# Cross-attention with layer norm: the last unit split by halves of the queries, from weighing to stores

**Profile.** The page is one execution under the profiler, slowest core; times in us unless marked ns, Lnnn a source line. Parts: engine busy times, 40 slices in busy tenths (PEclk is TensorE's granted clock), DMA queues, the critical chain, the costliest instruction groups (busy, mean ns, idle before and its releaser), DMA issues.

```text
span 65.8 us, 1263 instructions; the slowest of 8 cores (64.2 to 65.8 us)
## 1 busy us (share of the span) xinstructions
PE 51.5 (78%) x387; PEld 40.7 (62%) x387; DVE 52.0 (79%) x111; ACT 44.1 (67%) x92; POOL 37.6 (57%) x58
## 2 busy tenths in 40 slices
PE   2950659998996999996899799999999999960000
PEld 2710559797995689595469579498695885640000
DVE  3679097729999999999999969969799598988400
ACT  5980396578479499999499999996966792320000
POOL 4788339569999404994001999157183498757000
PEclk9999955559999999999999999999999999999965
DMA  0877999899940000000000000000200102213320
GB/s 0 189 97 247 304 321 280 262 304 294 77 56 0 10 0 0 0 0 0 5 5 0 0 10 0 0 5 0 80 0 30 60 0 80 80 55 106 105 80 12
DMA packets 3772, 5.19 MB, mean 79 GB/s; under 512 B 432, under 2 KB 2224, under 8 KB 3760
## 3 DMA queue, kind: packets, MB, share of 16 engines
q1 hardware_dynamic: 3760, 5.05, 29.2%
HBM read 4.00 MB, written 1.05 MB: 77 GB/s over the span
## 4 chain that ended last, share of the span: by engine, by line
PE 42%; DVE 27%; DMA 9%; issue 6%; ACT 5%; SPq 2%; POOL 1%; DVEq 0%; POOLq 0%; ACTq 0%
PE sc L911 10%; PE p_w L937 9%; DMA wq_in<-wq 9%; DVE row_max L652 7%; DVE q_lo L618 6%; PE sc L842 5%; PE p_q L813 4%; DVE x_lo L600 4%; PE p_v L953 4%; PE p_q L953 3%; PE p_v L797 3%; DVE q_max L748 2%; DVE neg_max L664 2%; PE sc L878 2%; ACT probs L519 2%
## 5 line engine op out<-in xcount | busy, mean ns | idle before, releaser
L320 POOL TENSOR_TENSOR k_hi<-kT_hi,head_rows 64x512 fp32r<-64x512 f32 x7 | 7.7, 1105 | 11.5 <-PE sc L911 9.1
L652 DVE TENSOR_REDUCE row_max<-sc 128x16 f32<-128x1024 f32 x8 | 9.8, 1224 | 2.7 <-PE sc L842 2.6
L320 POOL TENSOR_TENSOR k_lo<-kT_lo,head_rows 64x512 fp32r<-64x512 f32 x8 | 8.9, 1117 | 1.6 <-DVE kT_lo L610 1.1
L519 ACT ACTIVATE probs<-sc 128x512 f32<-128x512 f32 x16 | 9.1, 594 | 0.8 <-PE sc L911 0.5
L509 ACT ACTIVATE q_max<-sc 64x256 fp32r<-64x256 f32 x16 | 6.1, 379 | 3.5 <-PE sc L878 3.4
L842 PEld LDWEIGHTS sc<-k_hi,q_mask 128*128 128x128 f32 x32 | 5.1, 223 | 2.8 <-issue 2.6
L911 PE MATMUL sc<-q_mask,k_hi 128*128 128x256 f32 x32 | 6.7, 292 | 0.0
L842 PE MATMUL sc<-k_hi,q_mask 128*128 128x256 f32 x32 | 6.5, 339 | 0.1
L366 POOL TENSOR_TENSOR rstd<-var_eps,neg_half 128x1 f32<-128x1 f32 x6 | 3.3, 551 | 5.8 <-DVE var_eps L702 5.6
L911 PE MATMUL sc<-q_max,k_lo 128*128 128x256 f32 x32 | 6.4, 283 | 0.0
L911 PE MATMUL sc<-q_lo,k_hi 128*128 128x256 f32 x32 | 6.4, 283 | 0.0
(11 more groups left out here) (98 smaller groups left out, 132.9 us busy)
## 6 DMA issues: line engine op xcount, KB each, us to landing
xT<-x_t SPq DMA_DIRECT2D x4, 256.0 KB, 5.9
x_in<-x SPq DMA_DIRECT2D x4, 256.0 KB, 6.3
out<-y SPq DMA_DIRECT2D x8, 128.0 KB, 2.0
cT<-ctx_t SPq DMA_DIRECT2D x2, 128.0 KB, 4.5
wk_sb<-wk SPq DMA_DIRECT2D x1, 256.0 KB, 5.4
wq_in<-wq SPq DMA_DIRECT2D x1, 256.0 KB, 6.1
wv_sb<-wv SPq DMA_DIRECT2D x1, 256.0 KB, 6.4
wo_sb<-wo SPq DMA_DIRECT2D x1, 256.0 KB, 7.1
```

Of the source, the lines that this page charges most:

```text
L320: return pool.tensor_tensor(to, kT[r, :, b % PB, :].bitcast(F32).unsqueeze(2).to_broadcast([r.stop - r.start, NG, HH, BK]), head_rows[r, : ...
L519: last = act.activation(probs[u % 2][:, half * 2:half * 2 + 2, :], sc[u % 2][:, half, :].rearrange("p (c s) -> p c s", c=2), ACT.Exp, scal ...
L652: dve.tensor_reduce(row_max[u % 2][:, kb, :], sc[u % 2][:, :, :].rearrange("p h (r c) -> p (h r) c", c=BK), AX.X, ALU.max).then_inc(s_max_ ...
```

**Old kernel.**

| what | us |
|---|---|
| time, median of 3 runs (range) | 67.62 (67.11 to 68.13) |
| the profiled execution: its own time / span | 67.8 / 65.8 |
| spans of the 8 cores | 64.2 to 65.8 |
| busy PE / DVE / ACT / POOL | 51.5 / 52.0 / 44.1 / 37.6 |
| weighing of the last unit, 16 matmuls on PE, from / to | 54.47 / 55.53 |
| reciprocal on ACT, from / to | 55.60 / 56.44 |
| last instruction of DVE ends | 61.58 |

**Task.**

```python
def reference(q, k, v, wq, wk, wv, wo, gamma, beta, mask):   # q = x, k = v = ctx_1024
    B, S, D, H = 32, 256, 256, 16; HD = 16
    qs = (q @ wq).reshape(B, S, H, HD).transpose(0, 2, 1, 3)
    ks = (k @ wk).reshape(B, S, H, HD).transpose(0, 2, 1, 3)
    vs = (v @ wv).reshape(B, S, H, HD).transpose(0, 2, 1, 3)
    scores = jnp.einsum('bhqd,bhkd->bhqk', qs, ks) / jnp.sqrt(HD)
    scores = jnp.where(mask[:, None], -jnp.inf, scores)
    attn = jnp.einsum('bhqk,bhkd->bhqd', jax.nn.softmax(scores), vs)
    out = attn.transpose(0, 2, 1, 3).reshape(B, S, D) @ wo + q
    mu = out.mean(-1, keepdims=True)
    var = ((out - mu) ** 2).mean(-1, keepdims=True)
    return (out - mu) / jnp.sqrt(var + 1e-5) * gamma + beta
```

**Modification.** The last unit has its own functions. Its weighing writes queries 0 to 127 into `p_w[1]` and queries 128 to 255 into `p_w[0]`, by matmuls of 128 columns instead of 256, and signals each half. Reciprocal and quotients go half by half. On DVE the scaling of tile 4 now stands ahead of the last quotients. Statistics, variance and power go tile by tile, and on DVE each of the last two tiles is centred and scaled in turn.

```diff
--- before.py
+++ after.py
@@ -141,6 +141,10 @@
         def out_bank(b, t):
 
             return sc[UNITS % 2][:, t, 0:D] if b == B - 1 else p_out[t][:, 0:D]
+
+        def last_weighed(t):
+
+            return p_w[(UNITS - 1 + t) % 2]
 
         def z_of(b, t):
 
@@ -408,10 +412,11 @@
                         affine(*divmod(n - 1, QT))
                 affine(*divmod(EARLY[-1], QT))
 
-                pool.wait_ge(s_var, TILES)
-                pool.tensor_tensor(rstd[1][:, :], var_eps[1][:, :], neg_half[:, :].to_broadcast([P, QT]),
-                                   ALU.pow).then_inc(s_rstd, QT)
-                pool.wait_ge(s_rstd, TILES)
+                for t in range(QT):
+                    pool.wait_ge(s_var, LAST + t + 1)
+                    pool.tensor_tensor(rstd[1][:, t:t + 1], var_eps[1][:, t:t + 1], neg_half[:, :],
+                                       ALU.pow).then_inc(s_rstd, 1)
+                    pool.wait_ge(s_rstd, LAST + t + 1)
 
             take_way(pool, rest)
 
@@ -529,6 +534,15 @@
                     act.activation(guess[u % 2][:, :], p_w[u % 2][:, 0:S], ACT.Ln).then_inc(s_log, 1)
                     act.wait_ge(s_log, u + 1)
                     act.activation(guess[u % 2][:, :], guess[u % 2][:, :], ACT.Exp, scale=-1.0).then_inc(s_guess, 1)
+
+                def last_guess(t):
+
+                    u, cols = UNITS - 1, slice(t * P, (t + 1) * P)
+                    act.wait_ge(s_weighed, (u + 1) * blocks + t)
+                    act.wait_ge(s_attn, u - 1)
+                    act.activation(guess[u % 2][:, cols], last_weighed(t)[:, cols], ACT.Ln).then_inc(s_log, 1)
+                    act.wait_ge(s_log, u + 1 + t)
+                    act.activation(guess[u % 2][:, cols], guess[u % 2][:, cols], ACT.Exp, scale=-1.0).then_inc(s_guess, 1)
 
                 def normalise(b, t):
                     m, i = b % 2, EARLY.index(b * QT + t) + 1
@@ -569,7 +583,11 @@
                         copy_v(blocks, 0, 1)
                     if u < UNITS - 1:
                         normalise_of(u - 1)
-                    guess_recip(u)
+                    if u < UNITS - 1:
+                        guess_recip(u)
+                    else:
+                        for t in range(QT):
+                            last_guess(t)
                     if u in COPY_AT:
                         copy_q(COPY_AT[u], 1)
                 normalise(*divmod(EARLY[-1], QT))
@@ -665,7 +683,7 @@
                                       top.rearrange("p (h q r) -> p q h r", h=2, q=QT),
                                       -BIG / 2, -1.0, ALU.max, ALU.mult).then_inc(s_neg_max, 1)
 
-                def quotients(u, parts=1):
+                def quotients(u):
 
                     b, g = divmod(u, NG)
                     dve.wait_ge(s_guess, u + 1)
@@ -677,10 +695,21 @@
                     dve.wait_ge(s_rough, u + 1)
                     if b >= 2:
                         dve.wait_ge(s_out_mm, QT * (b - 1))
-                    for n in range(parts):
-                        cols = slice(n * S // parts, (n + 1) * S // parts)
-                        dve.scalar_tensor_tensor(attn[b % 2][:, g, cols], miss[:, cols], 2.0, rough[:, cols],
-                                                 ALU.subtract, ALU.mult).then_inc(s_attn, 1)
+                    dve.scalar_tensor_tensor(attn[b % 2][:, g, :], miss[:, :], 2.0, rough[:, :],
+                                             ALU.subtract, ALU.mult).then_inc(s_attn, 1)
+
+                def last_quotients(t):
+
+                    u, cols = UNITS - 1, slice(t * P, (t + 1) * P)
+                    b, g = divmod(u, NG)
+                    dve.wait_ge(s_guess, u + 1 + t)
+                    dve.wait_ge(s_attn, u + t)
+                    dve.tensor_tensor(miss[:, cols], last_weighed(t)[:, cols], guess[u % 2][:, cols], ALU.mult)
+                    dve.scalar_tensor_tensor(rough[:, cols], last_weighed(t)[:, S + t * P:S + (t + 1) * P], -1.0,
+                                             guess[u % 2][:, cols], ALU.mult, ALU.mult).then_inc(s_rough, 1)
+                    dve.wait_ge(s_rough, u + 1 + t)
+                    dve.scalar_tensor_tensor(attn[b % 2][:, g, cols], miss[:, cols], 2.0, rough[:, cols],
+                                             ALU.subtract, ALU.mult).then_inc(s_attn, 1)
 
                 def residual(b, t):
 
@@ -702,17 +731,15 @@
                     dve.tensor_scalar(var_eps[m][:, t:t + 1], moments[m][:, t, 1:2], EPS, None,
                                       ALU.add).then_inc(s_var, 1)
 
-                def last_moments():
-
-                    for t in range(QT):
-                        dve.wait_ge(s_out_mm, LAST + t + 1)
-                        dve.bn_stats(stats[1][:, t, :], z_of(B - 1, t)).then_inc(s_stats, 1)
-                    for t in range(QT):
-                        dve.wait_ge(s_stats, LAST + t + 1)
-                        dve.bn_aggr(moments[1][:, t, :], stats[1][:, t, :]).then_inc(s_moments, 1)
-                    dve.wait_ge(s_moments, TILES)
-                    dve.wait_ge(s_rstd, LAST)
-                    dve.tensor_scalar(var_eps[1][:, :], moments[1][:, :, 1], EPS, None, ALU.add).then_inc(s_var, QT)
+                def last_moments(t):
+
+                    dve.wait_ge(s_out_mm, LAST + t + 1)
+                    dve.bn_stats(stats[1][:, t, :], z_of(B - 1, t)).then_inc(s_stats, 1)
+                    dve.wait_ge(s_stats, LAST + t + 1)
+                    dve.bn_aggr(moments[1][:, t, :], stats[1][:, t, :]).then_inc(s_moments, 1)
+                    dve.wait_ge(s_moments, LAST + t + 1)
+                    dve.wait_ge(s_rstd, LAST - QT + t + 1)
+                    dve.tensor_scalar(var_eps[1][:, t:t + 1], moments[1][:, t, 1:2], EPS, None, ALU.add).then_inc(s_var, 1)
 
                 def centre(b, t):
                     m = b % 2
@@ -755,12 +782,13 @@
                         if at == u:
                             residual(b, t)
                 centre(*divmod(LATE[0], QT))
-                quotients(UNITS - 1, QT)
                 scale(*divmod(LATE[0], QT))
-                last_moments()
+                for t in range(QT):
+                    last_quotients(t)
+                for t in range(QT):
+                    last_moments(t)
                 for t in range(QT):
                     centre(B - 1, t)
-                for t in range(QT):
                     scale(B - 1, t)
 
             take_way(dve, rest)
@@ -940,6 +968,24 @@
                                              stop=(kb == blocks - 1), skip_group_check=True)
                     last.then_inc(s_weighed, 1)
 
+                def last_weigh(kb):
+
+                    u = UNITS - 1
+                    b, g = divmod(u, NG)
+                    pe.wait_ge(s_exp, u * blocks + kb + 1)
+                    for t in range(QT):
+                        if kb == 0:
+                            pe.wait_ge(s_attn, u - 1 + t)
+                        cols = slice(t * P, (t + 1) * P)
+                        for n in range(2):
+                            for c in range(PG):
+                                last = pe.matmul(last_weighed(t)[c * PQ:(c + 1) * PQ, n * S + t * P:n * S + (t + 1) * P],
+                                                 v_pair[:, kb, b, g * PG + c, :] if n else ones_pair[:, :],
+                                                 probs[u % 2][:, c, cols], start=(kb == 0 and n == 0),
+                                                 stop=(kb == blocks - 1), skip_group_check=True)
+                        if kb == blocks - 1 or t == QT - 1:
+                            last.then_inc(s_weighed, 1)
+
                 def out_project(b, t):
                     pe.wait_ge(s_wo, 16)
                     if b == 0:
@@ -989,10 +1035,11 @@
                             out_project(b, t)
                     if u + 1 < UNITS:
                         turn_max(u + 1)
-                    weigh(u, 0)
+                    weigh_of = last_weigh if u == UNITS - 1 else lambda kb: weigh(u, kb)
+                    weigh_of(0)
                     for kb in range(1, blocks):
                         scores(u, kb)
-                        weigh(u, kb)
+                        weigh_of(kb)
                     if u + 2 < UNITS:
                         max_scores(u + 2)
                     elif u + 2 == UNITS:
```

**Forecast.** The prediction took a serial tail after the last unit's exponentials to bound the kernel; delayed quotients and repeated small steps, less a hidden wait, put the last store 0.5 later: 67.6 + 0.5 = 68.1 us, range 67.4 to 68.7.

**Effect.** New time over old: 1.020, so slower.

The changed kernel took 68.61 us (median of 4 runs, 68.55 to 68.73), beside 67.38 us for the kernel before in the same session (67.11 to 68.13, 4 runs): a ratio of 1.020, with a 95% interval of 1.014 to 1.026. Timed again (6 runs beside 11 of before) it gave 1.014 (1.007 to 1.021). It is slower, by 1.2 us in the first timing and 0.9 in the second; whether by 2% the intervals leave open. Ratios leave out the executions in which the cores of one die ran longer at a lower granted clock, as some did here, while medians and ranges in us count all.

A forecast was written before the change was run, and what follows sets the result against it.

The forecast's parts named there:

- An earlier reciprocal finds DVE occupied: Last unit: first reciprocal about 0.5 us sooner, but DVE busy until 56.54 centring an earlier tile, so no earlier quotients.
- The scaling put ahead delays the quotients by 0.5: DVE, before the last quotients: the earlier tile's 0.48 us scaling needs POOL's power, so runs from 56.55 to 57.0.
- The quotients by halves take 1.5 us (57.0 to 58.5): DVE: half 0 ends at 57.8 (before 57.5), half 1 at 58.5 (before 57.75); two half-width products 0.49, one full 0.42.
- The statistics and the end by tiles cost little: DVE's end: statistics begin at 58.6 instead of 58.34; second tile leaves at about 62.05 instead of 61.58.
- small steps done twice: DVE's statistics, taken tile by tile, need their small steps twice: about 0.3 us more.
- hidden wait: DVE's end: the 0.19 us wait for the power is won, hiding behind the second tile.
- The first tile leaves as before: End of the tail: the first of the last two tiles leaves at about 61.15, as before.
- The rival, half-width matmuls that take as long as full ones: PE's weighing: 32 matmuls take 2.1 us instead of 1.06, giving 69.0 us; chance of over 2% slower 0.06.
- 0.47 us were forecast for the tail: End of the tail: second tile leaves at about 62.05 instead of 61.58, so the last store goes out 0.5 later.
- 0.1 us between the last quotient and the statistics: DVE: last quotients end at 58.5, statistics can begin at 58.6.

**Why the prediction had the direction right and the size wrong.**

The main cause of the slower time is a longer chain on DVE. In the tail (from the start of the last unit's weighing on PE to DVE's last instruction) almost everything waits for DVE, and the change made this stretch 8.06 us long instead of 7.11. That is 0.95 us, beside 1.2 and 0.9 us in the two timings of the whole kernel; what the first has beyond the tail isn't assigned. DVE is busy for 7.44 us of it, 0.99 more than before, but 0.33 of these are no work: one quotient stood while POOL was in a product. Tiles 4 and 5, of 128 queries each, are those of the last batch but one, which DVE and POOL still have to finish in the tail. Taken apart on the chip, by runs with parts of the change, the 0.95 us are:

| part of the change | tail, us | adds |
|---|---|---|
| kernel before | 7.11 | |
| halves of weighing, reciprocal and quotients alone | 7.38 | 0.27 |
| with them the end by tiles (order as before) | 7.62 | 0.24 |
| with both, tile 4's scaling ahead of the quotients (the changed kernel) | 8.06 | 0.44 |
| the changed kernel, but POOL's product short | 7.73 | -0.33 |

The end by tiles alone, on the kernel before, also cost 0.24 (7.35). The scaling ahead, put into the kernel before, cost 0.47 with hardly more busy time (0.07), because there it had filled a wait of DVE for PE's projection. In the changed kernel it cost 0.44. Of this 0.33 is the new collision with POOL; the other 0.11 isn't taken apart.

These are prices in the tail. The whole time is less exact: with the scaling ahead alone it rose by 0 to 0.5 us, with the end by tiles alone by -0.5 to 0.2, and with POOL's product short it was -0.2 to 0.5 us above before although the tail was 0.62 above. Why the last two lie below their tails is open.

Point by point:

- *An earlier reciprocal finds DVE occupied: held.* The reciprocal of the first half came 1.33 us after the start of the weighing (before, the whole one came 1.97 after it). With the order left as it was, the quotients still began at 2.00, behind DVE's centring of tile 4.
- *The scaling put ahead delays the quotients by 0.5: held.* They began at 2.53 instead of 2.00.
- *The quotients by halves take 1.5 us (57.0 to 58.5): this step failed.* They took 2.06. The first half took 0.81 us of the 0.8 forecast, the second 1.25 of 0.7. Two things were missed. First, the forecast priced the instructions by the 0.49 us that two half-width quotients take in a row, and left out the waits between dependent ones. Each half now has its own wait for `rough`, and the second half's first product waits until the first half's quotient is written: 57.67 to 58.06 is 0.39 us, where the two half-width quotients of before start 0.20 apart. Without any collision the halves take 1.73 us instead of 1.28. Second, the delay moved the very last quotient into POOL's product for tile 5, which ran from 58.34 to 59.06; the forecast had no such collision. The quotient started at 58.59 and ended at 59.21, 0.33 us late. With POOL's product cut to 8 columns it took 0.29 instead of 0.62, and the tail fell by 0.33.
- *The statistics and the end by tiles cost little: too low.* The forecast's terms were 0.3 for small steps done twice less 0.19 for a hidden wait, so 0.1, though its own times (58.6 to 62.05) allow 0.2: 3.45 us from the first statistics to DVE's end, beside 3.24 before. Measured were 3.56. The small steps cost about what was forecast, 0.35 for 0.3: from the first statistics to the first centring 1.64 us instead of 1.29, in part because the second tile's statistics waited for a projection that ended at 59.96. The 0.19 was hardly won: from the first centring to the end it was 1.91 instead of 1.95, since each scaling now comes right behind the centring that it depends on, 0.52 us after its start, where independent ones start 0.40 apart. By itself this part cost 0.24.
- *The first tile leaves as before: wrong.* Its scaling ended 7.15 us after the weighing's start instead of 6.71, so the split didn't even bring the first tile forward.
- *The rival, half-width matmuls that take as long as full ones: fell.* The weighing's 32 matmuls ran from 54.62 to 55.70, 1.08 us, as the 16 had taken 1.06.

So 0.47 us were forecast for the tail and 0.95 came. The delay was foreseen and its kind too, but not the collision. The term for the halved quotients was short by 0.56 and that for the end by 0.11; against that the forecast had put 0.1 us between the last quotient and the statistics, and these overlapped by 0.08. The Trainium skill's page "VectorE: DVE Perf Modes", section "The TRN2 errata — SBUF-src ops pay a fixed extra latency per instruction", gives the time of an fp32 tensor_tensor as its columns plus 151 cycles at 0.96 GHz, checked there at 512 and 2048 columns. Worked out from it, an estimate is 0.29 us for 128 columns and 0.42 for 256. The trace agrees: `miss`, a tensor_tensor with one operand in PSUM, took 0.28 to 0.29 on halves and 0.42 at full width, so a half costs two thirds of a whole.

**What to carry to other kernels.**

Before counting the earlier start of a split step, look at the timeline of the engine that takes up the first half: here DVE was occupied when it came, and the halves alone cost 0.27 us. That the same split pays where that engine is free was not tried. On an engine that works almost without a break, a split adds instructions and waits between dependent ones, and an instruction that had filled a wait is best left in it (0.47 us here). And when a DVE step moves later, look at which long POOL instruction it now falls on (0.33 us here).

**What the runs showed of the hardware.**

In these traces a quotient on DVE, with both tensor operands in SBUF, that starts well within a 256-column POOL product with both operands in SBUF is shown as longer, without idle time before it, and ends a fixed time after POOL's product. In the changed kernel the 128-column quotient ended 0.15 us after it (59.21 after 59.06), and shortening that product took the extra 0.33 us away. The kernel before has it at full width, one unit earlier, in the timelines of DVE and POOL:

```profile
53.02 0.62 DVE L682 SCALAR_TENSOR_TENSOR attn<-miss,rough 128x256 f32<-128x256 f32 x1
```

```profile
52.62 0.74 POOL L378 TENSOR_TENSOR y<-y,gamma_sb 128x256 f32<-128x256 f32 x1
```

It ended at 53.64, 0.28 us after POOL's product did at 53.36; in most other units the same instruction takes 0.42. This is so on every core of all eight traces (0.60 to 0.64 us). A quotient that began with only 0.07 to 0.09 us of such a product left took its usual 0.42. It goes both ways: with DVE's scaling 0.06 us ahead, POOL's product took 1.00 us instead of 0.72. The Trainium skill's page "SBUF — State Buffer", section "SBUF: two separate sides", describes this as an exclusive lock on a port pair, taken for the whole instruction by whichever starts first. For the long products the traces agree. For POOL's narrow powers (one column) they don't: two of them, 0.55 us and more each, filled 56.09 to 57.27 in the changed trace, and DVE's centring and scaling, each with two SBUF operands, started in that time and took their usual 0.48 us. There the measurement decides: these powers, which read SBUF too, did not hold DVE for their whole length.
